# Block transposes on VectorE in place of TensorE transposes for the ternary weights of a second feed-forward product

**Profile.** The page is one execution under the profiler, slowest core; times in us unless marked ns, Lnnn a source line. Parts: engine busy times, 40 slices in busy tenths (PEclk is TensorE's granted clock), DMA queues, the critical chain, the costliest instruction groups (busy, mean ns, idle before and its releaser), DMA issues.

```text
span 992.8 us, 20672 instructions
## 1 busy us (share of the span) xinstructions
PE 976.2 (98%) x8762; PEld 693.2 (70%) x8762; DVE 682.8 (69%) x1137; ACT 517.8 (52%) x892; POOL 264.4 (27%) x136
## 2 busy tenths in 40 slices
PE   7999999899999999999999999999999999999998
PEld 6666666588985555589885444444447999999987
DVE  6636553744474999869988999999977664565501
ACT  4777766321224455532328787788887434434410
POOL 2100000000028011001244556556665322322200
PEclk9999999999999999999999999999999999999999
DMA  9335331211112432232334334334235545546431
GB/s 283 110 133 193 122 113 50 85 44 44 44 43 81 123 100 84 77 106 86 96 139 181 111 123 138 130 107 125 96 122 187 183 136 192 184 146 214 133 112 43
DMA packets 66555, 119.56 MB, mean 120 GB/s; under 512 B 5728, under 2 KB 35424, under 8 KB 66336
## 3 DMA queue, kind: packets, MB, share of 16 engines
q1 hardware_dynamic: 66464, 118.25, 36.5%
HBM read 92.80 MB, written 25.17 MB: 119 GB/s over the span
## 4 chain that ended last, share of the span: by engine, by line
PE 88%; DVE 7%; issue 3%; ACT 1%; POOL 1%; DMA 0%; DVEq 0%; SPq 0%; POOLq 0%
PE pj L905 23%; PE pj L854 22%; PE pj L446 19%; PE pj L678 11%; PE tr L413 6%; PE pj L488 2%; PE sc L536 2%; PE sc L510 2%; DVE xs L1830 1%; PE sc L433 1%; DVE wb L1781 1%; DVE gsum L1778 1%; POOL xnat L355 1%; DVE stats L1836 1%; DMA xs<-in_x 0%
## 5 line engine op out<-in xcount | busy, mean ns | idle before, releaser
L905 PE MATMUL pj<-ternP,hsplit 128*128 128x256 bf16 x2048 | 228.2, 273 | 0.0
L378 POOL TENSOR_TENSOR wb<-wb,gscale 128x1024 bf16<-128x1024 bf16 x64 | 124.1, 1938 | 372.0 <-DVE wb L1783 372.0
L905 PEld LDWEIGHTS pj<-ternP,hsplit 128*128 128x128 f16 x2048 | 199.1, 98 | 22.7
L678 PE MATMUL pj<-owt,ot_hi 128*128 128x256 f16 x1024 | 169.8, 273 | 0.6 <-DVE xs L1830 0.6
L854 PE MATMUL pj<-xf_lo,ternP 128*128 128x512 f16 x512 | 155.1, 380 | 0.0
L854 PE MATMUL pj<-xf_hi,ternP 128*128 128x512 f16 x512 | 155.0, 379 | 0.0
L446 PE MATMUL pj<-xt_hi,wboth 128*128 128x512 f16 x512 | 148.2, 380 | 0.8 <-DVE xt_lo L1506 0.6
L678 PE MATMUL pj<-owt,ot_lo 128*128 128x256 f16 x512 | 139.7, 273 | 0.0
L1339 ACT ACTIVATE turned<-tr,up 128x128 bf16<-128x128 bf16 x256 | 69.3, 382 | 98.8 <-PE tr L413 98.8
L1778 DVE TENSOR_REDUCE gsum<-wb 128x16 f32<-128x1024 bf16 x64 | 77.6, 1213 | 45.9 <-ACT wb L1324 45.7
L678 PEld LDWEIGHTS pj<-owt,ot_hi 128*128 128x128 f16 x1024 | 99.1, 98 | 12.6 <-issue 0.6
(11 more groups left out here) (186 smaller groups left out, 1347.7 us busy)
## 6 DMA issues: line engine op xcount, KB each, us to landing
wf<-in_L_ffn_W_fc SPq DMA_DIRECT2D x32, 512.0 KB, 3.9
ternary_kept<-turned SPq DMA_DIRECT2D x64, 256.0 KB, 2.0
ternP<-ternary_kept SPq DMA_DIRECT2D x64, 256.0 KB, 2.9
wf<-in_L_ffn_W_proj SPq DMA_DIRECT2D x32, 512.0 KB, 4.7
scan<-in_L_attn_w_qkv SPq DMA_DIRECT2D x9, 512.0 KB, 5.3
xs<-in_x SPq DMA_DIRECT2D x8, 512.0 KB, 11.4
wnat<-in_L_xattn_Wq SPq DMA_DIRECT2D x8, 512.0 KB, 3.7
scan<-in_L_xattn_Wout SPq DMA_DIRECT2D x8, 512.0 KB, 6.1
```

What stands on the lines that cost most here:

```text
L378: nc.gpsimd.tensor_tensor(part, part, gscale[u][:, :].unsqueeze(2).to_broadcast([P, GR, GROUP]), ALU.mult).then_inc(tern_ready, 1)
L678: last = nc.tensor.matmul(part, ot[op][:, k, i * P:(i + 1) * P], owt[pair][:, :, wp, k, :], start=(k == 0 and op == wp and i % 2 == 0), st ...
L905: last = nc.tensor.matmul(pj[s][n][:, (i % 2) * WIDE:(i % 2 + 1) * WIDE], hsplit[:, blk, part, i * P:(i + 1) * P], ternP[c // 2 % 2][:, :, ...
```

**Timings so far.**

| | us |
|---|---|
| median of 3 runs | 995.01 |
| the profiled execution | 994.81 |
| its span in the profile | 992.8 |
| PE busy | 976.2 |
| DVE busy | 682.8 |
| ACT busy | 517.8 |
| POOL busy | 264.4 |
| DMA, q1, share of 16 engines | 36.5% |

**Task.**

```python
def _ternary_weight(w, group_size):          # group_size 64, along a row
    wb = w.astype(jnp.bfloat16)
    wg = wb.reshape(-1, group_size)
    scale = jnp.clip(jnp.mean(jnp.abs(wg), axis=-1, keepdims=True), 1e-08, None)
    q = jnp.clip(jnp.round(wg / scale), -1.0, 1.0)
    qs = (q * scale).reshape(w.shape).astype(w.dtype)
    return w + jax.lax.stop_gradient(qs - w)
...
w1 = _ternary_weight(W_fc, GROUP)            # (4096, 1024)
h = jnp.einsum('bsd,hd->bsh', x, w1)
h = jnp.square(jax.nn.relu(h))
hn = _rms_norm(h)
w2 = _ternary_weight(W_proj, GROUP)          # (1024, 4096)
return jnp.einsum('bsh,dh->bsd', hn, w2)
```

**Modification.** For chunks 37 (`TURNED_HERE`) to 63, the ones made during the second product, VectorE transposes 32 x 32 blocks within each group of 32 partitions, directly from `wb` into `turned` (`turn_ternary`). Such a transpose doesn't move data between the four groups of partitions. So the load has to put each block column on its group: the hidden columns of the piece are cut into four runs of 256, each run goes to one group of 32 partitions, and the 128 output rows into four sets of 32, each of which becomes 256 columns of `wf`. Each set is one DMA, four for a chunk in place of one. Within a run of 256 the transpose takes every eighth column, n * 8 + k. The hidden row order that comes out is (1024-piece, partition, k); w1's chunks are loaded in the same order, each as 128 rows of 4 KB with eight rows from one to the next. The five w2 chunks 32 to 36 are still transposed by TensorE, now from columns with a step of 8. ScalarE applies the scale per hidden row in place in `turned` (`weigh_ternary`), and SP's store waits for that. VectorE calls `turn_ternary(made - 1)` ahead of `quantise(made)` in each step.

```diff
+        TURNED_HERE = made_in(HB) - 1
+        BLOCK = 32
+        QUAD = P // BLOCK
+
+        def wf_loads(c):
+            late = max(0, (c - TURNED_HERE) // 2 + 1)
+            return 16 * (c // 2 + 1) + 16 * (QUAD - 1) * late
+
+        def by_blocks(c):
+            return wb[c % 3][:, :].rearrange("p (a n k) -> p k a n", a=QUAD, k=KD)
+
+        def columns(c, m):
+            return wb[c % 3][:, :].rearrange("p (n k) -> p k n", k=KD)[:, m]
...
                 pe.wait_ge(tern_ready, c + 1)
-                turned_in[c] = transpose_group([wb[c % 3][:, m * P:(m + 1) * P] for m in range(KD)], identb,
-                                               lambda t: t[:, :].bitcast(BF16))
+                turned_in[c] = transpose_group([wb[c % 3][:, m * P:(m + 1) * P] if c < HB else columns(c, m)
+                                                for m in range(KD)], identb, lambda t: t[:, :].bitcast(BF16))
...
-                    if i % 4 == 3:
-                        ternary_transposes(made_in(c + i // 4) - 1)
...
-                load_w(wf[c % 2][:, :], rows_of(w1, c) if c < HB else
-                       w2[cols(2 * d2 + q % 2), q // 2 * D:(q // 2 + 1) * D], wf_in[c % 2])
+                if c < HB:
+                    rows = w1.rearrange("(q n k) d -> q k n d", q=Q, k=KD)[c // KD, c % KD]
+                    sp.dma_start(wf[c % 2][:, :], rows).then_inc(wf_in[c % 2], 16)
+                elif c < TURNED_HERE:
+                    load_w(wf[c % 2][:, :], w2[cols(2 * d2 + q % 2), q // 2 * D:(q // 2 + 1) * D], wf_in[c % 2])
+                else:
+                    for b in range(QUAD):
+                        row = (2 * d2 + q % 2) * P + b * BLOCK
+                        part = w2[row:row + BLOCK, q // 2 * D:(q // 2 + 1) * D].rearrange("o (a f) -> a o f", a=QUAD)
+                        load_w(wf[c % 2][:, cols(b, D // QUAD)], part, wf_in[c % 2])
...
-                b, n = turned_in[c]
-                sp.wait_ge(tr_free[b], n)
+                if c < TURNED_HERE:
+                    b, n = turned_in[c]
+                    sp.wait_ge(tr_free[b], n)
+                else:
+                    sp.wait_ge(tern_weighed, c - TURNED_HERE + 1)
...
-                act.wait_ge(wf_in[c % 2], 16 * (c // 2 + 1))
+                act.wait_ge(wf_in[c % 2], wf_loads(c))
...
+            def weigh_ternary(c):
+
+                if c >= CHUNKS:
+                    return
+                act.wait_ge(tern_turned, c - TURNED_HERE + 1)
+                for k in range(KD):
+                    blk = (c - HB) % Q * KD + k
+                    last = nc.scalar.activation(turned[c % 2][:, k, :], turned[c % 2][:, k, :], ACT.Copy,
+                                                scale=up2[:, blk:blk + 1])
+                last.then_inc(tern_weighed, 1)
...
-                take_ternary(made - 1)
+                weigh_ternary(made - 1)
...
+            def turn_ternary(c):
+
+                if c >= CHUNKS:
+                    return
+                dve.wait_ge(tern_ready, c + 1)
+                dve.wait_ge(tern_stored[c % 2], 16 * (c // 2))
+                nc.vector.transpose(turned[c % 2][:, :, :].rearrange("p k (a n) -> p k a n", a=QUAD),
+                                    by_blocks(c)).then_inc(tern_turned, 1)
...
                 made = made_in(c)
+                turn_ternary(made - 1)
                 if made < CHUNKS:
                     quantise(made, made % 2, False)
```

More of the change, by code:

```diff
@@ L254, in perceiver_layer @@
         ternT_used = sem("ternT_used")
+        tern_turned, tern_weighed = sem("tern_turned"), sem("tern_weighed")
         tr_full = [sem(f"tr_full{b}") for b in range(2)]
```

**Predicted.** TensorE bounds the kernel before; removing 12.0 us of transposes gives 982.8, but four-engine loads at 8.5 us a chunk land chunk 62 at 957, passes end at 1009, plus 3.3 and 2.0: 1014.5 us, range 985 to 1030.

**Outcome.** The edit cost 1.4% of the run time.

The changed kernel takes **1009.4 us** (median of 4; 1007.9 to 1010.0) against 994.9 us for the kernel before on the same chip: a ratio of 1.0144, 95% interval 1.0126 to 1.0161, 14.5 us slower. The profiled execution has a span of 1006.9 us.

What follows compares the result with a forecast made beforehand.

Steps and rivals of the forecast that it cites:

- the four-engine loads set the pace: Raw loads from chunk 37 run on 4 DMA engines, 8.5 us a chunk against TensorE's 7.0; forecast given 0.70.
- VectorE's round: VectorE's work per chunk in the second product: 3.9 + 2.0 + 1.2 = 7.1 us against TensorE's 6.99; costed at nothing.
- the sum: Forecast total of 1014.5 us, from chunk 62 landing at 957 and the late passes that follow.
- What is removed: TensorE's 27 groups of eight transposes for chunks 37 to 63: 12.0 us gained, 982.8 us if nothing comes late.
- Four engines: Each partial load, four column blocks outermost, goes to the same 4 DMA engines rather than 16.
- The price of a packet on them: A 1 KB packet of the partial loads costs 49 ns; 128 packets take 6.25 us a chunk.
- the round at which I said that the loss equals the gain: Loads on four engines at 44 ns a packet, 7.6 us a chunk, lose as much as the 12 us gained.
- Chunks 37 to 39 at nothing: These chunks load during the first product, three made in four steps of 7.4 us, and cost nothing.
- an end of 2.4: Upper end for one VectorE block transpose, 2.4 us against 1.2 taken, if 16-byte-step reads go at half rate.
- a rival at 0.05: Loads spread over 16 engines, but VectorE's round of 8.3 us bounds: 14 us of stalls, 997 us; chance 0.05.
- a margin of 7 us for the additions: Slack at quarter ends before TensorE needs VectorE's additions at tile 6; less 2 to 3 us a quarter, it survives.
- ScalarE, strided weights, row order at nothing: ScalarE's 3.3 of 7 us, 40 strided weight loads (0 to 1.7 us) and w1's new row order each cost nothing.

Runs made afterwards that it cites:

- e3: Changed kernel with raw loads cut by groups of 32 partitions (32 rows outermost) and turn_ternary(made - 1) placed after quantise(made): 986.2 us, ratio 0.9911.
- e1: Changed kernel with the raw loads of chunks 37 to 63 cut by groups of 32 partitions, 32 rows outermost, still four DMAs: 1005.0 us, ratio 1.0100.
- e2: Changed kernel with two VectorE lines exchanged, quantise(made) first and then turn_ternary(made - 1); loads as in the change: 1001.1 us, ratio 1.0064.
- e4: Changed kernel with VectorE's block transpose reading wb in steps of 1 element instead of 8 (product not the reference's): 1000.6 us, ratio 1.0053.
- e10: Changed kernel with loads cut by groups of 32 partitions and the transpose reading in steps of 1 element, still ahead of quantise: 985.5 us, ratio 0.9904.

**Why the prediction came out as it did.**

The direction and the size within its range were forecast; that the four-engine loads set the pace was not what happened. They stood second, behind VectorE's round. That the sum came within 5 us is luck: one term was too large by about what another lacked. By its steps:

- **What is removed**: 12.0 us off the path. Held. With everything else cured, 984.6 to 986.2 is reached, against 982.8 that this term alone gives; in e3 the rest is at the start of the stage, ahead of the third pass.
- **Four engines**: held, though no row of before could tell. The small packets and the busy share of about a quarter show it, and e1 against the changed kernel shows the other end. By the rule of the Trainium skill (DMA: Bandwidth & Descriptors, the section on the semaphore's 16) four was the number; the runs agree.
- **The price of a packet on them**: mis-sized. The 49 ns was the sum of the packets' recorded durations, shared out. Worked out in the same way, 27.2% of 16 engines over 4.5 us is 19.6 us, or 48 ns for each of the 408 packets, hardly other than 49. But four engines have only 18 us in that stretch, so the durations overlap, and the pace is 44. The loads' round is 7.6 us where they set the pace (e2) and not 8.5. That is the round at which I said that the loss equals the gain, which would be 995; the loads alone, with the gain of the transposes in (e2), take 1001.1, not 1014.5. Of the 6 us between, 2.7 are a later start: chunk 40 is converted at 772.7 us and not 770.
- **Chunks 37 to 39 at nothing**: missed. The load of chunk 38 delays the first transpose by 3.6 us against e1. It is all that the loads cost in the changed kernel.
- **VectorE's round**: this is the step that failed, in two terms. The transpose takes 2.02 us, not 1.2; 0.78 us of it is the step of 16 bytes (e4). I had the case as an end of 2.4 and as a rival at 0.05. The Trainium skill (SBUF — State Buffer, the note on cachelines) says that an access which crosses to a new 16-byte line pays a penalty; the two medians, 1.25 us with a step of one element against 2.02 with 16 bytes, agree, and I gave the rule too little weight. And the price of an overlong round was wrong: I counted its excess over 7.4 us, for 16 chunks, with a margin of 7 us for the additions. By that, 7.8 us would have cost 6. In e1 it costs 19 over e3: the excess over 7.0 us, in each of 24 rounds. The rounds run late from the first step of the stage, where VectorE starts behind `low_hidden`, and not from the first quarter's end; and TensorE waits already at tile 2 of the next quarter, for the additions of tiles 2 to 5, not only at tile 6:

```profile
885.89 1.65 DVE L1990 SCALAR_TENSOR_TENSOR x<-pj,rstd,x 128x256 f32<-128x256 f32 x4
```

```profile
879.10 3.65 PE L920 MATMUL pj<-ternP,hsplit 128*128 128x256 bf16 x32 [0.83 <-DVE x L1990]
886.82 58.58 PE L920 MATMUL pj<-ternP,hsplit 128*128 128x256 bf16 x512 [4.07 <-DVE x L1990]
```

- **So the sum** of 1014.5 was made of a loads term 13 us too large and a VectorE term left at nothing. The changed kernel's 1009.4 is VectorE's pace, 1005.0 with the loads cured, and the 4 us that the load of chunk 38 costs at its start.
- **ScalarE, strided weights, row order at nothing**: held in the changed kernel but for 0.3 us of strided weights. ScalarE's eight scalings take 2.43 us against 2.17, hidden here; in e2's chain they stand between the loads.

**What to carry to other kernels.**

Taking work off the bounding engine leaves every other engine with the shorter step as its new limit; add up each engine's whole round, waits for others included, against that new step and not against the old one, and count from the first step. For a DMA, look at the outermost dimension, not only at the size of the pieces: here the same pieces in the same four DMAs ran on 4 engines or on 16 by the order of the loops. And when one cure gives little, keep it in while trying the next: two gave 4 and 8 us alone, and 23 together.

**What the runs showed that I had not expected.**

A stall can cost TensorE more than its length. After each wait of 4 us at a quarter's end its granted clock falls to its lower level. Busy time by stretch of the changed kernel (columns: us, PE, PEld, DVE, ACT, POOL, then the clock, DMA share, GB/s):

```profile
880.00:886.80 6.80, 2.75 (x26) 2.22 (x23) 6.45 (x10) 3.39 (x9) 0.89 (x2) 0.88 0.32 113
886.80:890.00 3.20, 3.19 (x16) 2.25 (x17) 2.76 (x4) 0.27 (x1) 1.15 (x1) 0.50 0.82 283
890.00:894.00 4.00, 4.00 (x29) 3.23 (x28) 3.83 (x7) 3.12 (x9) 0.16 (x1) 0.75 0.28 98
894.00:898.00 4.00, 4.00 (x39) 3.58 (x38) 2.78 (x4) 0.93 (x1) 1.74 (x1) 1.00 0.41 149
```

TensorE was busy 2.75 of the first 6.8 us, in which the clock begins to fall (0.88); then it is at 0.50, 1.2 GHz, to 890 us, and full again by 894. The 512 matmuls from 886.82 take 58.58 us; in e10, where the wait before them was 0.15 us, the same number takes:

```profile
870.27 56.12 PE L920 MATMUL pj<-ternP,hsplit 128*128 128x256 bf16 x512 [0.15 <-DVE x L1991]
```

2.5 us more, behind a stall of 4.1. The other two stalls of this length each stand before 480 matmuls; below, the changed kernel's, and then e10's:

```profile
824.33 53.93 PE L920 MATMUL pj<-ternP,hsplit 128*128 128x256 bf16 x480 [4.12 <-DVE x L1990]
949.36 54.24 PE L920 MATMUL pj<-ternP,hsplit 128*128 128x256 bf16 x480 [3.96 <-DVE x L1990]
```

```profile
926.54 52.62 PE L920 MATMUL pj<-ternP,hsplit 128*128 128x256 bf16 x480 [0.15 <-DVE x L1991]
```

1.3 and 1.6 us more (from 949.3 to 953.0 us the clock is at 0.60 on average). Together TensorE takes 5.4 us longer by the slower clock, a term that no part of the prediction had. But only the last 1.6 us of it lie on the chain that ended last. Up to 949.36 that chain is VectorE's rounds, one every 7.8 us whatever TensorE does; by it, a TensorE at full clock would have waited the longer for the additions. Here the slow clock cost the kernel time only where TensorE was what the end waited for.
